# Layer 2 of a four-layer kernel: attention units with two score memories, fixed PSUM banks by task, cross attention by pair element, a q stack in halves

## The chip, the cores and the metric

One core of a Trainium2 chip runs the whole program. The metric is device time in microseconds (us). The kernel before took 923.22 us (median of three runs, 922.77 to 926.25). The execution that the profiler recorded took 927.33 us, of which 925.4 us lie between the first and the last instruction (the span).

## The reference, cut to what matters

The input is 8 sequences of 128 rows by 256 channels with a context of the same shape. Four layers follow one another.

```
x = L0(x, ctx)                         # non-local block: 1x1 convolutions, batch norm
x = L1(x, ctx)                         # 16 heads of depth 8 over 256 positions, masked softmax,
                                       # mean and standard deviation of the values, instance norm
# L2: a transformer block, 16 heads of depth 16 over 128 positions
q, k, v = split(layernorm(x) @ w_qkv + b_qkv)
x = x + attention(q, k, v, self_mask) @ w_ao + b_ao
q = layernorm(x) @ w_q + b_q ;  k, v = split(ctx @ w_kv + b_kv)
x = x + attention(q, k, v, cross_mask) @ w_co + b_co
x = x + gelu(layernorm(x) @ w1 + b1) @ w2 + b2
x = L3(x, ctx)                         # recurrent block: token shift, five mixes, a scan, a gated MLP
# attention: s = (q @ k.T / 4) * mask - 10000 * (1 - mask); softmax(s) @ v, head by head
```

Everything of layer 2 is in float32.

## The kernel before, in words

The sequences are worked on in four pairs. Layers 0 and 1 of a pair are stage A, layers 2 and 3 are stage B. The program runs stage A of pair 0 alone, then three loop trips, each with stage A of pair `it` and stage B of pair `it - 1` interleaved, then stage B of pair 3 alone (`trips`). Each engine has its own generator for each stage, which yields the name of a phase before the work of that phase. `order()` makes one list out of the phases of both stages: `PHASES_B` in its order, and after the phases that `AMONG` names so many of stage A's. Every engine walks this one list, so the order of the work on each engine is written out by hand, and an engine never passes an instruction that waits.

Stage A uses the four PSUM banks `PA`, stage B the four banks `PB`. `WARM` adds matmuls without use (a 128x256 bf16 product with `ident`, L1038) after named phases on TensorE; there is one table for each of the four cases (first stage A, last stage B, and both stages of the loop).

Attention of layer 2 works in four units: unit 0 and 1 are self attention of the two sequences of the pair, unit 2 and 3 cross attention. A unit runs like this:
- scores: TensorE writes eight heads into two banks and eight into the other two (L1252); `half_at(u, i)` says which two, and alternates by unit;
- VectorE scales and masks a bank into the score memory `SM` (L864); GpSimd adds the fill of the masked places (L466, four per unit); VectorE takes the negated maxima (L870);
- ScalarE does 16 exponentials with their sums (L593);
- TensorE transposes the 16 heads in three parts (L1261: eight, four and four heads) back into the banks that the scores had; VectorE copies the first and third part out, ScalarE the second (L892, L599). `PT2` is the same memory as `SM`;
- TensorE multiplies with the values (L1274), ScalarE and VectorE scale by the reciprocal sums (L889, L601, L605, L820), TensorE projects (L1214), and VectorE adds the residual into `X3` (L825).

There is one score memory, one `NMX2`, `RS2` and `RR2`, one `KT` and one `V2`. The scores of unit 1 follow when unit 0's products are done. Between unit 1 and unit 2 stand, for both sequences together, keys and values of the context (L1192, L1206), layer norm (`ln(1)`: statistics L794, ScalarE's square root L553, VectorE's reciprocal L802, L804, transposes L1185, L558 and L809), and the query (L1199, L854, L580).

Layer 1 of stage A needs its queries and keys in three bf16 parts stacked along partitions. VectorE splits them (L685 to L688), and the SP queue writes them to DRAM and reads them back stacked (keys L404, L412; queries L417, L420, three DMAs out and three in for both sequences). The score matmuls of stage A are L1108, each followed by a maximum on VectorE (L723), 16 for each sequence; the first waits for all the stacks. The second pass over the scores, with exponentials, is L1134 and L543.

Of the kernel before, what the change touches and what calls it, by code (L numbers as in the profile page):

```python
# [41 lines left out]
STACK_DMAS = 1 + 2 * NSPLIT  # L42
# [20 lines left out]
CHAIN = {"dve_a": 32, "dve_b": 25, "act_b": 2}  # L63


def four_layers(nc, x, ctxt, kv_mask, self_mask, cross_mask, cols, rows, wa, ww_t, theta_w, wh, wo, w_ff1, w_ff2,
                w3, maa_w1, maa_w2, td_w1, td_w2, sel, gather, out):
    with ExitStack() as stack:
# [19 lines left out]
        q_dram = nc.dram_tensor("q_parts", (NSPLIT, D1, H1, PAIR * N), BF16, kind="Internal").ap()  # L88
# [49 lines left out]
        QS = sb("QS", [P, H1, PAIR * N], BF16)  # L138
# [27 lines left out]
        KT = AREA_B[:, 1024:1536].rearrange("p (c n) -> p c n", c=2)  # L166
        SM = AREA_B[:, 2048:4096].rearrange("p (h k) -> p h k", h=H2)
# [54 lines left out]
        k_out, q_out, mask_out = sem("k_out", K_SLOTS * 16), sem("q_out", NSPLIT * 16), sem("mask_out", 16)  # L222
# [31 lines left out]
        p_tr, p_out_dve, p_out_act = sem("p_tr", 12), sem("p_out_dve", 8), sem("p_out_act", 4)  # L254
# [134 lines left out]
        def sp_stage_a(sp, it):  # L391
# [168 lines left out]
        def act_stage_b(act, it):  # L560
            for a in range(2):
# [21 lines left out]
                if a == 0:  # L583
                    yield from keys()
# [866 lines left out]
```

## Time and profile before

| what | value |
|---|---|
| median of three runs | 923.22 us |
| the profiled execution | 927.33 us |
| its span | 925.4 us |
| stage A of pair 0 alone | 0 to 113.5 us |
| the three loop trips | 113.5 to 323.7, to 530.4, to 737.3 us |
| stage B of pair 3 alone | 737.3 to 925.4 us |
| TensorE busy, useless matmuls among them | 727.9 us |
| VectorE, ScalarE, GpSimd busy | 544.5, 341.1, 128.2 us |
| mean granted TensorE clock | 0.882 |

The stretches are cut at the first statistics of layer 2 (L794) of each pair. Busy time is the time in which an engine runs at least one instruction; the granted clock is 1.00 at 2.4 GHz and 0.50 at 1.2 GHz. A loop trip has the work of a stage A and of a stage B.

### The profile page before, as it was taken

The page shows a single profiled execution, that of the slowest core. Times are in us where ns is not written, and L with a number is a line of the kernel's source. Part 1 is how long each engine was busy: PE and PEld are TensorE (multiplying, and loading weights), DVE is VectorE, ACT ScalarE, POOL GpSimd, SP SyncE. Part 2 cuts the span into 40 slices and gives each one's busy share as a digit, 9 for nine tenths or more (in the row PEclk, how much of TensorE's full clock was granted, in tenths as well). Part 3 has the DMA queues.
Part 4 walks back from the last instruction along what each step waited for, and adds up shares of the span by engine and source line. Part 5 has one row for each costly group of instructions (what it writes and reads, how often), then busy time and mean ns, then how long its engine had stood idle before and what let it go on. Part 6 is the DMA issues. An engine that isn't in the chain of part 4 may idle for free.

```text
span 925.4 us, 13202 instructions
## 1 busy us (share of the span) xinstructions
PE 727.9 (79%) x4830; PEld 527.2 (57%) x4830; DVE 544.5 (59%) x1089; ACT 341.1 (37%) x934; POOL 128.2 (14%) x116
## 2 busy tenths in 40 slices
PE   6187687778897677988897587778897788798885
PEld 4123365656465465767465475657465676576664
DVE  3194365677468465678478465677468545532564
ACT  2004544533542245543542254543542244542111
POOL 5000022220201022220201022220201022310200
PEclk9657876999999786889999876999999899989989
DMA  2580032000000133000000132000000000000000
GB/s 84 127 352 3 14 95 69 1 3 4 1 1 7 37 73 79 1 4 3 1 1 7 39 81 69 1 3 4 1 1 7 12 1 1 1 1 1 0 1 12
DMA packets 13618, 27.82 MB, mean 30 GB/s; under 512 B 2557, under 2 KB 11821, under 8 KB 12461
## 3 DMA queue, kind: packets, MB, share of 16 engines
q1 hardware_dynamic: 9200, 16.80, 7.7%
q10 hardware_dynamic: 3648, 9.55, 2.8%
q8 instruction: 43, 0.70, 0.3%
q0 software_dynamic: 704, 0.59, 0.3%
q14 instruction: 23, 0.18, 0.1%
HBM read 21.41 MB, written 5.51 MB: 29 GB/s over the span
## 4 chain that ended last, share of the span: by engine, by line
PE 37%; issue 27%; DVE 21%; POOL 7%; ACT 4%; DMA 3%; SPq 1%; ACTq 0%; DVEq 0%; POOLq 0%
POOL AREA_B L466 6%; PE PB L1206 6%; PE PB L1192 5%; DVE MX L723 4%; PE PB L1357 3%; PE PB L1288 3%; PE PA L1148 3%; PE PA L1134 2%; DVE AREA_B L956 2%; PE PA L1038 2%; PE PB L1346 2%; DVE AREA_B L950 1%; DVE XI L975 1%; ACT AREA_B L593 1%; ACT AREA_A L543 1%
## 5 line engine op out<-in xcount | busy, mean ns | idle before, releaser
L1038 PE MATMUL PA<-ident 128*128 128x256 bf16 x802 | 117.4, 295 | 32.9 <-issue 11.6
L593 ACT ACTIVATE AREA_B<-AREA_B,NMX 128x128 f32<-128x128 f32 x256 | 99.0, 388 | 97.8 <-DVE NMX L870 97.8
L1038 PEld LDWEIGHTS PA<-ident 128*128 128x128 bf16 x802 | 82.7, 105 | 58.1 <-issue 21.0
L543 ACT ACTIVATE AREA_A<-PA 128x512 f32<-128x512 f32 x128 | 71.1, 595 | 67.6 <-PE PA L1134 66.7
L723 DVE TENSOR_REDUCE MX<-PA 128x2 f32<-128x512 f32 x128 | 79.9, 680 | 26.2 <-PE PA L1108 26.2
L466 POOL TENSOR_TENSOR AREA_B<-AREA_B,SFILL 128x512 f32<-128x512 f32 x32 | 39.8, 1263 | 303.5 <-DVE AREA_B L864 303.5
L1108 PE MATMUL PA<-KS,QS 96*128 96x256 bf16 x256 | 50.9, 322 | 24.7 <-DMA QS<-q_parts 19.6
L1261 PE MATMUL PB<-ident,AREA_B 128*128 128x128 f32 x256 | 47.6, 338 | 24.6 <-ACT AREA_B L593 24.5
L870 DVE TENSOR_REDUCE NMX<-AREA_B 128x4 f32<-128x512 f32 x64 | 43.6, 685 | 36.6 <-POOL AREA_B L466 36.6
L466 POOL TENSOR_TENSOR AREA_B<-AREA_B,CFILL 128x512 f32<-128x512 f32 x32 | 39.9, 1268 | 137.8 <-DVE AREA_B L864 137.8
L1134 PE MATMUL PA<-QS,KS 128*128 128x256 bf16 x256 | 48.8, 296 | 12.6 <-ACT AREA_A L543 9.8
L1261 PEld LDWEIGHTS PB<-ident,AREA_B 128*128 128x128 f32 x256 | 37.8, 176 | 33.8 <-ACT AREA_B L593 31.8
L1108 PEld LDWEIGHTS PA<-KS,QS 96*128 96x128 bf16 x256 | 23.0, 107 | 46.2 <-issue 22.1
L593 ACT ACTIVATION_READ_ACCUMULATOR AREA_B<-AREA_B,NMX 128x1 f32 x256 | 47.8, 187 | 0.0
L471 POOL TENSOR_TENSOR AREA_B<-AREA_B,LNT 128x512 f32<-128x512 f32 x16 | 20.0, 1268 | 181.3 <-DVE AREA_B L926 180.6
L1134 PEld LDWEIGHTS PA<-QS,KS 128*128 128x128 bf16 x256 | 19.1, 101 | 43.7 <-ACT AREA_A L543 36.4
L762 DVE COPY OT<-PA 128x256 f32<-128x256 f32 x32 | 13.3, 423 | 50.7 <-PE PA L1148 50.5
L1252 PE MATMUL PB<-AREA_B 32*128 32x128 f32 x512 | 40.8, 309 | 2.5 <-DVE X L825 2.5
L1252 PEld LDWEIGHTS PB<-AREA_B 32*128 32x128 f32 x512 | 34.9, 209 | 10.5 <-issue 5.6
L956 DVE TENSOR_TENSOR_SCAN AREA_B<-WS,AREA_B 128x256 f32<-128x256 f32 x64 | 39.0, 671 | 0.3
L1274 PE MATMUL PB<-AREA_B,V 128*32 128x128 f32 x512 | 38.3, 297 | 0.0
L864 DVE SCALAR_TENSOR_TENSOR AREA_B<-PB,CMASK 128x512 f32<-128x512 f32 x32 | 20.6, 685 | 26.6 <-PE PB L1252 26.6
(227 smaller groups left out, 1346.3 us busy)
## 6 DMA issues: line engine op xcount, KB each, us to landing
KS<-k_parts SPq DMA_DIRECT2D x12, 384.0 KB
QS<-q_parts SPq DMA_DIRECT2D x12, 384.0 KB
k_parts<-AREA_A SPq DMA_DIRECT2D x20, 128.0 KB, 2.4
W<-in_w_ff_dram ACTq DMA_DIRECT2D x2, 1024.0 KB, 11.4
W<-in_w_dram ACTq DMA_DIRECT2D x1, 2048.0 KB, 16.7
q_parts<-AREA_A SPq DMA_DIRECT2D x12, 128.0 KB, 2.4
WH<-in_wh_dram ACTq DMA_DIRECT2D x1, 1536.0 KB, 6.5
CTX<-in_ctxt_dram SPq DMA_DIRECT2D x4, 256.0 KB, 2.8
```

The costliest lines, as they stand in the source:

```text
L466: nc.gpsimd.tensor_tensor(SM[:, hs, :], SM[:, hs, :], fill.unsqueeze(1).to_broadcast([P, 4, C]), ALU.add).then_inc(sc_filled, 1)
L543: nc.scalar.activation(PT[:, u % (2 * G), :, :], PA[:, u % 2, :], ACT.Exp).then_inc(t_exp, 1)
L593: last = nc.scalar.activation(SM[:, h, :], SM[:, h, :], ACT.Exp, bias=NMX2[:, h:h + 1], accum_out=RS2[:, n:n + 1])
L723: v.tensor_reduce(MX[:, b, :, h], PA[:, u % 3, :].rearrange("p (q k) -> p q k", q=2), AX.X, ALU.max).then_inc(s_max, 1)
L956: last = v.tensor_tensor_scan(ST3[:, e, j, :], WS[:, e, :, :].rearrange("p b t -> p (b t)"), KV3[:, j, :, :].rearrange("p b t -> p (b t)") ...
L1038: nc.tensor.matmul(to, pattern[:, 0:128], pattern, start=True, stop=True)
L1108: last = mm(PA[:, u % 3, q * N:(q + 1) * N], QS[0:K_SCORES, h, o:o + 128], KS[0:K_SCORES, h, b * N:(b + 1) * N], start=True, stop=True)
L1134: last = mm(PA[:, u % 2, k * N:(k + 1) * N], KS[:, h, o:o + 128], QS[:, h, b * N:(b + 1) * N], start=True, stop=True)
L1192: last = mm(PB[:, bank, e * T:(e + 1) * T], w(c, e), src(c), start=(c == 0), stop=(c == 1))
L1206: last = mm(PB[:, bank, b * N:(b + 1) * N], src(c, b), w(c), start=(c == 0), stop=(c == n - 1))
L1252: last = mm(PB[:, g, t * C:(t + 1) * C], QT[32 * g:32 * g + 32, t, b * C:(b + 1) * C], KT[32 * g:32 * g + 32, t // 2, b * C:(b + 1) * C], ...
L1261: last = tr(PB[:, h // 4, (h % 4) * C:(h % 4 + 1) * C], SM[:, h, :], ident[:, :])
```

## The change

- There are two score memories (`SM[u % 2]`, the second in a new `AREA_C` that `K3`, `V3`, `G3` and `RUK` of layer 3 share), and two each of `NMX2`, `RS2`, `RR2`, `KT` and `V2`. GpSimd clears the second `V2` in each trip.
- PSUM banks of stage B go by task: 0 and 1 are for scores (only the second half of unit 0 uses 2 and 3), 2 for the transposes, 3 for the products and the projection. The transposes go four heads at a time through bank 2, the first part copied out by ScalarE, three by VectorE.
- One written list `ATTENTION` replaces the nested loops: the scores of unit 1 stand before the exponentials of unit 0, keys and values of the context stand among unit 0, and layer norm and query of the cross attention are done for each sequence by itself, so that unit 2 starts before unit 1 has ended.
- This norm uses no square root of ScalarE: GpSimd adds epsilon (one column) and raises to the power of -0.5.
- The q stack goes through DRAM in two halves, one for each sequence; the scores of stage A wait for their own half.
- `AMONG` and `WARM` are new tables. The written counts of useless matmuls go from 116 to 123 (first stage A), 409 to 247 (last stage B), 75 to 24 and 201 to 121 (loop, stage A and B).

```diff
-        for a in range(2):
-            PHASES_B += layer_ln(a) + [("q", a), ("kv", a)] if a == 0 else [("ln", 1), ("kv", 1), ("hat", 1), ("q", 1)]
-            for u in (2 * a, 2 * a + 1):
-                PHASES_B += [("score", u, 0)] + ([("tail", u - 1)] if u % 2 else []) + [("score", u, 1), ("exp", u, 0), ("exp", u, 1)]
-                PHASES_B += [("norm", u)] + [("turn", u, n) for n in range(3)] + [("ctx", u, 0), ("ctx", u, 1)]
-            PHASES_B += [("tail", 2 * a + 1)]
+        ATTENTION = [("score", 0, 0), ("score", 0, 1), ("max", 0, 0), ("score", 1, 0), ("exp", 0, 0), ("exp", 0, 1),
+                     ("move", 0), ("exp", 0, 2), ("exp", 0, 3), ("kv", 1), ("max", 0, 1), ("turn", 0, 0), ("turn", 0, 1),
+                     ("score", 1, 1), ("turn", 0, 2), ("sums", 0), ("max", 1, 0), ("turn", 0, 3), ("ctx", 0, 0),
+                     ("exp", 1, 0), ("max", 1, 1), ("ctx", 0, 1), ("exp", 1, 1), ("turn", 1, 0), ("tail", 0), ("move", 1),
+                     ("exp", 1, 2), ("res", 0), ("norm", 0), ("turn", 1, 1), ("hat", 1, 0), ("turn", 1, 2), ("exp", 1, 3),
+                     ("query", 0), ("sums", 1), ("turn", 1, 3), ("score", 2, 0), ("ctx", 1, 0), ("ctx", 1, 1), ("tail", 1),
+                     ("max", 2, 0), ("exp", 2, 0), ("res", 1), ("norm", 1), ("score", 2, 1), ("exp", 2, 1), ("hat", 1, 1),
+                     ("turn", 2, 0), ("max", 2, 1), ("move", 2), ("query", 1), ("turn", 2, 1), ("exp", 2, 2),
+                     ("score", 3, 0), ("exp", 2, 3), ("turn", 2, 2), ("ctx", 2, 0), ("sums", 2), ("max", 3, 0),
+                     ("turn", 2, 3), ("score", 3, 1), ("exp", 3, 0), ("ctx", 2, 1), ("exp", 3, 1), ("turn", 3, 0),
+                     ("tail", 2), ("max", 3, 1), ("move", 3), ("exp", 3, 2), ("turn", 3, 1), ("exp", 3, 3), ("turn", 3, 2),
+                     ("res", 2), ("sums", 3), ("turn", 3, 3), ("ctx", 3, 0), ("ctx", 3, 1), ("tail", 3), ("res", 3)]
+        PHASES_B += layer_ln(0) + [("q", 0), ("kv", 0)] + ATTENTION
...
-        AMONG = ((2, ('ln', 0)), (1, ('hat', 0)), (1, ('exp', 0, 0)), (1, ('norm', 0)), (1, ('turn', 0, 2)),
-                 (3, ('hat', 1)), (1, ('score', 2, 0)), (1, ('score', 2, 1)), (1, ('exp', 2, 0)), (1, ('norm', 2)),
-                 (1, ('turn', 2, 1)), (2, ('turn', 2, 2)), (1, ('ctx', 2, 0)), (2, ('score', 3, 0)), (2, ('score', 3, 1)),
-                 (1, ('norm', 3)), (1, ('turn', 3, 1)), (2, ('turn', 3, 2)), (1, ('ctx', 3, 0)), (3, ('ln', 2)),
...
+        AMONG = ((2, ('ln', 0)), (1, ('hat', 0)), (2, ('score', 0, 1)), (1, ('score', 1, 0)), (2, ('exp', 1, 3)),
+                 (3, ('sums', 1)), (1, ('turn', 1, 3)), (1, ('ctx', 1, 0)), (1, ('ctx', 1, 1)), (1, ('hat', 1, 1)),
+                 (3, ('max', 2, 1)), (2, ('query', 1)), (2, ('score', 3, 0)), (1, ('max', 3, 0)), (2, ('score', 3, 1)),
+                 (1, ('exp', 3, 0)), (2, ('turn', 3, 1)), (1, ('sums', 3)), (1, ('turn', 3, 3)), (2, ('ctx', 3, 0)),
+                 (1, ('ln', 2)), (3, ('hat', 2)), (3, ('ff', 0)), (1, ('ff', 2)), (3, ('ff', 3)), (1, ('ln', 3)),
...
+            for b in range(PAIR):
+                for part in range(NSPLIT):
+                    sp.dma_start(q_dram[b, part].rearrange("d h n -> h d n"),
+                                 QKP[:, 0, part, b * N:(b + 1) * N]).then_inc(q_out[b], 16)
+            for b in range(PAIR):
+                sp.wait_ge(q_out[b], due(q_out[b], it, NSPLIT * 16))
+                for i in range(NSPLIT):
+                    sp.dma_start(QS[NSPLIT * D1 * i:NSPLIT * D1 * (i + 1), b, :, :],
+                                 q_dram[b].rearrange("s d h n -> (s d) h n")).then_inc(q_in[b], 16)
...
+                elif phase[0] == "norm":
+                    b = phase[1]
+                    pool.wait_ge(ln_var, due(ln_var, it, 2 + b))
+                    nc.gpsimd.tensor_tensor(VEP[:, b:b + 1], BMV[:, b, 1:2], eps[:, :], ALU.add).then_inc(var_eps, 1)
+                    pool.wait_ge(var_eps, due(var_eps, it, b + 1))
+                    nc.gpsimd.tensor_tensor(RSD[:, b:b + 1], VEP[:, b:b + 1], minus_half[:, :], ALU.pow).then_inc(ln_rsd, 1)
...
+                if kind == "score":
+                    i, bank = phase[2], banks_at(u, phase[2])
...
+                    if (u, i) == (0, 1):
+                        pe.wait_ge(v2_ready, due(v2_ready, it, 1))
+                    elif (u, i) == (1, 0):
+                        pe.wait_ge(sc_masked, due(sc_masked, it, 2))
+                    elif i:
+                        pe.wait_ge(sc_masked, due(sc_masked, it, 4 * u + 2))
...
+                elif kind == "hat":
+                    b = phase[2]
+                    pe.wait_ge(ln_hat, due(ln_hat, it, 2 + b))
+                    pe.wait_ge(sc_masked, due(sc_masked, it, 8 + 4 * b))
```

## Rows read from the trace of the kernel before

**Rows 1.** The page: busy time by engine.

```profile
PE 727.9 (79%) x4830; PEld 527.2 (57%) x4830; DVE 544.5 (59%) x1089; ACT 341.1 (37%) x934; POOL 128.2 (14%) x116
```

**Rows 2.** Busy time by stretch, with granted clock and DMA: stage A alone, trip two, stage B alone.

```profile
0.00:113.50 113.50, 69.98 (x446) 35.55 (x446) 49.66 (x107) 26.05 (x48) 11.68 (x14) 0.76 0.37 116
...
323.70:530.40 206.70, 167.82 (x1109) 124.20 (x1109) 134.85 (x271) 84.27 (x232) 30.15 (x27) 0.89 0.10 23
...
737.30:925.40 188.10, 153.12 (x1057) 120.64 (x1057) 89.92 (x172) 62.16 (x191) 26.09 (x21) 0.95 0.01 4
```

**Rows 3.** The same view: attention of the last stage B and of trip two.

```profile
747.37:823.99 76.62, 62.10 (x563) 48.78 (x563) 37.96 (x68) 37.16 (x150) 19.94 (x16) 0.96 0.00 1
337.55:417.87 80.32, 66.45 (x509) 51.81 (x509) 53.89 (x99) 39.35 (x154) 20.96 (x17) 0.81 0.20 41
```

**Rows 4.** The same view: feed-forward of layer 2 in trip two, then alone.

```profile
417.90:442.30 24.40, 20.07 (x114) 16.15 (x111) 19.54 (x46) 6.98 (x13) 0.00 (x0) 1.00 0.01 3
...
825.00:843.00 18.00, 16.87 (x88) 14.08 (x87) 2.21 (x7) 6.78 (x12) 0.00 (x0) 1.00 0.00 1
```

**Rows 5.** The same view: layer 3 alone, then in trip two.

```profile
843.20:925.40 82.20, 63.27 (x339) 48.53 (x336) 44.38 (x80) 12.94 (x21) 6.15 (x5) 0.92 0.01 4
441.20:530.40 89.20, 68.87 (x423) 46.41 (x422) 54.21 (x107) 32.37 (x55) 9.19 (x10) 0.94 0.04 12
```

**Rows 6.** Groups of instructions, 749 to 824 us: busy, mean ns, idle before.

```profile
L1038 PE MATMUL PA<-ident 128*128 128x256 bf16 x189 | 26.5, 284 | 4.3 <-DVE X L825 3.1 <-DVE AREA_B L854 1.2
L593 ACT ACTIVATE AREA_B<-AREA_B,NMX 128x128 f32<-128x128 f32 x64 | 24.8, 388 | 25.8 <-DVE NMX L870 25.8
```

**Rows 7.** VectorE's groups in the same stretch, shapes kept apart.

```profile
L892 DVE COPY AREA_B<-PB 128x1024 f32<-128x1024 f32 x4 | 4.9, 1215 | 0.0
L892 DVE COPY AREA_B<-PB 128x512 f32<-128x512 f32 x4 | 2.8, 692 | 1.8 <-PE PB L1261 1.8
```

**Rows 8.** The chain of waits, 749 to 824 us: start, us, what.

```profile
748.58 0.70 DVE AREA_B L864
749.35 2.50 POOL AREA_B L466 x2
...
755.26 3.20 ACT AREA_B L593 x16
...
772.18 3.19 ACT AREA_B L593 x16
...
789.38 1.11 PE PB L1252 x19
...
803.52 1.11 PE PB L1252 x16
...
810.70 2.03 PE PB L1252 x16
...
815.55 3.20 ACT AREA_B L593 x16
818.79 0.66 PE PB L1261 x4
819.45 1.00 PE PB L1274 x16
...
822.41 1.14 PE PB L1214 x4
```

**Rows 9.** ScalarE in order of time, 776 to 792 us.

```profile
777.95 1.28 ACT L553 ACT_TABLE_LOAD   x1
781.73 0.30 ACT L553 ACTIVATE SDV<-BMV,eps 128x2 f32<-128x2 f32 x1 [2.50 <-DVE BMV L798]
```

**Rows 10.** VectorE's maxima of stage A in trip two's attention, 338.8 to 417.9 us.

```profile
L723 DVE TENSOR_REDUCE MX<-PA 128x2 f32<-128x512 f32 x19 | 12.0, 680 | 0.0
```

**Rows 11.** Stage A alone: who ended a wait of L1108; the SP queue's q issues.

```profile
  DMA QS<-q_parts: 19.6, 1
...
25.54 1.83 SPq L417 DMA_DIRECT2D q_parts<-AREA_A  x3
35.31 1.11 SPq L420 DMA_DIRECT2D QS<-q_parts  x3
```

**Rows 12.** GpSimd in order of time at the start; then the fills' durations (min/median/max).

```profile
0.38 0.10 POOL L1442 MEMSET const-float32-0.0<- 128x1 f32 x1 [0.38 <-issue]
...
L466 POOL TENSOR_TENSOR AREA_B<-AREA_B,CFILL x32: 1262/1267/1276, 174.7 to 814.8; 128x512 f32<-128x512 f32 x32
```

More of the change, by code:

```diff
@@ L41 @@
 K_SCORES = ROW_MAX
-STACK_DMAS = 1 + 2 * NSPLIT
+STACK_DMAS = 1 + NSPLIT
 K_SLOTS = 2 * NSPLIT - 1
@@ L199, in four_layers @@
         R3 = sb("R3", [P, 2, T])
-        K3 = sb("K3", [P, 2, T])
-        V3 = sb("V3", [P, 2, T])
-        G3 = sb("G3", [P, 2, T])
+        K3, V3, G3, RUK = (AREA_C[:, k * 2 * T:(k + 1) * 2 * T].rearrange("p (e t) -> p e t", e=2) for k in range(4))
         S0 = sb("S0", [P, 2, PAIR, D3])
-        RUK = sb("RUK", [P, 2, T])
         EX3 = RUK
@@ L221, in four_layers @@
         state_in = sem("state_in", PAIR * 2 * 16)
-        k_out, q_out, mask_out = sem("k_out", K_SLOTS * 16), sem("q_out", NSPLIT * 16), sem("mask_out", 16)
+        k_out, mask_out = sem("k_out", K_SLOTS * 16), sem("mask_out", 16)
+        q_out, q_in = ([sem(f"q_{way}{b}", NSPLIT * 16) for b in range(PAIR)] for way in ("out", "in"))
         stack_in = sem("stack_in", STACK_DMAS * 16)
@@ new lines, in keys @@
+            def keys(a, bank):
+                act.wait_ge(kp_mm, due(kp_mm, it, a + 1))
+                for c in range(2):
+                    last = nc.scalar.activation(KT[a][:, c, :], PB[:, bank, c * T:(c + 1) * T], ACT.Identity,
+                                                bias=cv(("bk_self", "bk_cross")[a], c))
+                last.then_inc(kt_ready, 1)
+            yield from act_ln(act, it, 0, "ln1_s", "ln1_b")
+            yield ("q", 0)
+            act.wait_ge(qp_mm, due(qp_mm, it, 2))
@@ new lines, in act_stage_b @@
+            for par in range(2):
+                last = nc.scalar.activation(QT[:, 2 + par, :], PB[:, 1, 0:T], ACT.Identity, scale=cv("parity", par),
+                                            bias=cv("bq_self", 2 + par))
+            last.then_inc(qt_ready_act, 1)
+            yield ("kv", 0)
+            keys(0, 2)
+            for phase in ATTENTION:
+                yield phase
+                kind, u = phase[:2]
+                if kind == "exp":
+                    g = phase[2]
+                    act.wait_ge(sc_nmax, due(sc_nmax, it, 4 * u + g + 1))
+                    for h in range(4 * g, 4 * g + 4):
+                        n = head_at(h)
+                        last = nc.scalar.activation(SM[u % 2][:, h, :], SM[u % 2][:, h, :], ACT.Exp, bias=NMX2[u % 2][:, h:h + 1],
+                                                    accum_out=RS2[u % 2][:, n:n + 1])
+                    last.then_inc(sc_exp, 1)
+                elif kind == "move":
+                    act.wait_ge(p_tr, due(p_tr, it, 4 * u + 1))
+                    nc.scalar.activation(PT2[u % 2][:, 0:4, :], PB[:, 2, :], ACT.Copy).then_inc(p_out_act, 1)
+                elif kind == "sums":
@@ new lines, in values @@
+            def values(a, bank):
+                dve.wait_ge(vp_mm, due(vp_mm, it, a + 1))
+                for par in range(2):
+                    pair_of = lambda x: x.rearrange("p b (h r d) -> p b h r d", r=2, d=D2)[:, :, :, par, :]
+                    bias = rv(("bv_self", "bv_cross")[a]).unsqueeze(1).to_broadcast([P, PAIR, N])
+                    to = V2[a][:, :, :, par * D2:(par + 1) * D2].rearrange("p b (h r) d -> p b h r d", r=2)[:, :, :, par, :]
+                    last = v.tensor_tensor(to, pair_of(PB[:, bank, :].rearrange("p (b n) -> p b n", b=PAIR)), pair_of(bias), ALU.add)
+                last.then_inc(v2_ready, 1)
@@ new lines, in dve_stage_b @@
+            dve.wait_ge(wb_in, 16 * 14)
+            yield from ln(0, X2, ("ln1_s", "ln1_b"), lambda: add_bias(0, X2, "b_ao"))
+            yield ("q", 0)
+            dve.wait_ge(cross_in, due(cross_in, it, 16))
+            v.tensor_scalar(CFILL[:, :, :], CMASK[:, :, :], -1.0, 10000.0, ALU.add, ALU.mult)
+            step(v.tensor_scalar(SFILL[:, :], SMASK[:, :], -1.0, 10000.0, ALU.add, ALU.mult))
+            dve.wait_ge(qp_mm, due(qp_mm, it, 1))
+            for par in range(2):
+                last = v.tensor_scalar(QT[:, par, :], PB[:, 0, 0:T], cv("parity", par), cv("bq_self", par), ALU.mult, ALU.add)
```

474 lines of the change are left out of this document (226 added, 248 removed), and 11 rows, old and new, of the table WARM.

## The prediction, before the changed kernel ran

> **What bounds the kernel now.** I read the page first, then busy time by stretch, then the groups of instructions and the chain of waits inside layer 2. The page has no engine that is full without help: TensorE is busy 79% of the span, but a part of that is useless matmuls, and VectorE has 59% [rows 1]. By stretch, stage B alone takes 188.1 us and a loop trip, which holds a stage A as well, 206.7 us [rows 2]; stage A alone has 49.7 us of VectorE work and 113.5 us of time. So a loop trip costs only 18.6 us more than stage B by itself: stage B is a chain of latencies, and stage A fits into its holes. What shortens stage B's chain shortens every trip, until the holes are too few for stage A's work.
>
> Attention is the part the change touches. Alone it takes 76.6 us, from the first score matmul to the last residual, with VectorE busy 38.0, ScalarE 37.2 and GpSimd 19.9; in trip two it takes 80.3 us with VectorE busy 53.9 [rows 3]. Alone no engine is over half full apart from TensorE, and 26.5 of TensorE's 62.1 us are the useless L1038 [rows 3, 6]. ScalarE stands still 25.8 us for the maxima [rows 6]: each unit goes scores, mask, fill, maxima, exponentials, transposes, products, one after the other, with one score memory. The chain of waits shows these very pieces in turn [rows 8].
>
> **Attention, last stage B (alone).** I walk the new list with the durations of before, from t = 0 at the first score matmul. Eight heads of scores take 1.11 us on TensorE, a mask 0.70 on VectorE (two in about 1.3), two fills 2.50 on GpSimd [rows 8], a maximum about as long as a mask, an exponential 0.40 with its sum (eight take 3.20), four transposes 0.66, a half of the products 1.00, a projection 1.14 [rows 8], a copy of four heads 0.6 to 0.7 [rows 7].
> - Unit 0: masks end at 2.5 and 3.8, the four fills at 7.0, its exponentials run from 4.5. ScalarE must move the first transposed bank between the second and third group (`move`), which waits for TensorE behind the context's keys and values: exponentials end at 12.2 (before: 755.26 + 3.20 - 747.37 = 11.1 [rows 8]). Unit 0 alone gains nothing.
> - Unit 1: its first scores are at 2.6, its second at 9.8, its exponentials begin at 13.9 and end at 23.5, with unit 0's tail, norm and query among them. Before they ended at 772.18 + 3.19 - 747.37 = 28.0 [rows 8].
> - Unit 0's residual ends at 18.8, statistics 19.5, GpSimd 20.5, normalised and transposed 21.4, query 24.3. Unit 2's scores start at 24.4, where before they start at 42 (789.38 less 747.37) [rows 8].
> - Unit 2: exponentials from 29.3 to 38.8, with a hole while norm and query of sequence 1 go by. Unit 3: from 39.8 to about 47. From the last exponential to the last residual it took 5.2 us (815.55 + 3.20 to 823.99) [rows 3, 8]. That ends at 52.2.
> I add 2.3 us, about 0.05 us for each of some 45 handovers that I rounded away, and take 54.5. The gain is 76.6 - 54.5 = 22 us. Floor: ScalarE's 37.2 us plus 4.5 ahead and 5.2 behind, 47, a gain of 30. The other end is a walk in which unit 3 isn't overlapped, a gain of 12.
>
> Parts of this that I cost at nothing: the two table loads for the square root and back (1.28 us each) go, but the first ended at 779.23 and its square root waited for the statistics until 781.73 [rows 9], so it was hidden. VectorE copies three banks of four heads where it copied eight heads in 1.2 and four in 0.7 [rows 7]: the same time in three pieces. GpSimd's clearing of the second `V2` is 1024 columns; between a 0.10 us clearing of one column and a 1.27 us fill [rows 12] it is hidden before the first fill; without that cover 1.3 us per trip.
>
> GpSimd's two one-column operations are new to the trace. Bounds are 0.10 and 1.27 us each [rows 12]; for the pair I took 1.0 in all (0.2 to 2.5), nearer the small one. They are on the path twice a trip, in place of 0.30 on ScalarE [rows 9] and a short reciprocal; 1.5 us more would cost up to 3 us a trip, 12 in all.
>
> **Attention in a loop trip.** Stage A's share has to go in. AMONG puts 32 phases of stage A before layer norm 2, where it had 26: the value and query projections go right behind unit 0's scores and the maxima of stage A behind unit 1 and later. (1) The projections stand ahead of unit 0's exponentials on ScalarE, TensorE and VectorE: TensorE projects, ScalarE copies, TensorE multiplies, VectorE adds, ScalarE adds, TensorE projects, ScalarE copies. By the walk ScalarE's first exponential moves from 4.5 to 9.1, and unit 0 ends 4.5 us later. (2) Then 25 maxima of 0.63 us (12.0 / 19) [rows 10] and one reduction of 1.9 us, 17.6 us on VectorE. Alone VectorE has 54.5 - 38.0 = 16.5 us of holes; I let a third of the 17.6 fall into them and put 11.7 on the path. Sum: 54.5 + 4.5 + 11.7 = 70.7 us, against 80.3: 9.6 us gained. Check by fullness: VectorE's 53.9 us plus 6 more maxima make 57.7 us, 82% of 70.7, where it had 67% of 80.3 [rows 3]. At 92% the stretch is 63 us, a gain of 17; at 75% it is 77, a gain of 3.
>
> Feed-forward has 11 phases of stage A where it had 16. In trip two it took 24.4 us against 18.0 alone, with TensorE busy 20.1 [rows 4]: it is bound by TensorE, and five score pairs fewer give 5 x 0.4 = 2 us. Layer 3 took 89.2 us in the trip against 82.2 alone [rows 5]; its phases are moved about (more of stage A under the scans), worth 1 us (-2 to +4). What lies before the first scores is left alone. Per trip 9.6 + 2 + 1, rounded to 13; three trips 39 us (9 to 66).
>
> **The q stack in halves.** Alone, the first L1108 waits 19.6 us for the loads of QS [rows 11]. The writes go out at 25.54, the loads at 35.31 [rows 11], and the first matmul at 44.76, so 1.2 MB of loads take 9.4 us. Half of them are enough for sequence 0: 4.7 us, of which I take 4.6. The queue now issues six writes instead of three, 1.83 us more on SP [rows 11], behind which the loads wait; but the writes landed at the end of the keys' loads in any case. Ends: -7 and +2 us. In the loop the loads lie under attention. The weights' DMAs now wait for the second half, at about the same time as before.
>
> **Sum.** 4.6 + 39 + 22 = 65.6 us off the profiled span of 925.4: 859.8 us, and 1.9 us around it make 861.7. The median of the runs shown is 0.44% below the profiled execution (923.22 against 927.33), so I forecast 858 us.
>
> **TensorE's clock.** Useless matmuls drop by 63 to 124 in the tables of attention. In attention the granted clock was 0.96 alone with 189 of them and 0.81 in trip two, where the first two units have none [rows 3, 6]. I take the clock as it was: the fillers go where real work comes closer together. The same 16 score matmuls took 1.11 us at 2.4 GHz and 2.03 at 1.2 GHz [rows 8], 83% more.
> The Trainium skill (TensorE: Matmul & The Clock Gate, "Loop structure matters more than you think") says that matmuls stay at the full clock when groups follow each other closely, and that a wait before each group lets it fall. By that rule the new list, still waiting for maxima at each group with fewer fillers, would lose what rival 2 below states; by the rows it stays near 0.9.
>
> **Rivals.**
> 1. *Stage A fills the holes.* The loop trips don't get shorter, as VectorE, ScalarE and TensorE are walked in one written order and stage A's phases now stand in the chain. For: the 4.5 us above and the 3 us end of the range. Against: VectorE had only 67% in that stretch. Time: 858 + 39 = 897 us.
> 2. *TensorE at the half clock*, the one that ends on the other side. TensorE's pieces on layer 2's chain are a quarter of 75 us alone, 19.5 us; at 1.2 GHz they grow by 83%, 16 us in each of four attentions, and feed-forward (16.9 us busy in 18.0, [rows 4]) by 14: 120 us if all of layer 2 ran so, 978 us. It is slower than before from 57% of layer 2's time at the half clock. In trip two's attention the share is 38% (0.81) already. Against: TensorE has the same work in less time.
> 3. *The overlap is better than my walk*, VectorE at 92% in the loop and ScalarE at its floor alone: 858 - 22 - 8 = 828 us.
> 4. *The overlap isn't had:* a wait on bank 2, which all transposes share, or on the residual before the products of the next unit, serves the units one by one. Only the halves of q and five phases of feed-forward remain: about 910 us. For: each transpose part waits for the copy of the last. Against: a copy is 0.7 us against 1.6 us of exponentials for four heads.
>
> **Chances.** Forecast (842 to 878) 0.58; rival 1 0.15; rival 3 0.15; rival 4 0.07; rival 2 0.05, of which it ends over the bound in 0.03. The range of 8 in 10 is 832 to 895. A change of 0.5% is what a measurement can tell here: faster by more 0.94, within 0.03, slower 0.03.
>
> **What would show it.** Unit 0's first score matmul to the last residual: 54 us alone, 71 in trip two. ScalarE's idle time before L593 in the last attention falls from 25.8 to under 10 us. The first L1108 at 40 us. Unit 2's scores about 24 us after unit 0's. Clock in trip two's attention at 0.8 or over. Feed-forward 22 us. The forecast is wrong if the loop trips stay over 203 us, or if the last stage B takes over 175 us.

## The result, and the profile after

The median went from 923.0 to 863.4 us (four runs of each, 857.9 to 867.8 after the change), a ratio of 0.934 with a 95% interval of 0.929 to 0.938. The forecast was 858 us with a range of 832 to 895. The profiled execution took 867.0 us and spans 865.3, against 925.4 before, 60.1 us less. In a later set of runs the same kernel ran again ("again" below): 860.1 us, ratio 0.929 (0.925 to 0.933), with a profiled span of 853.7.

The page of the changed kernel, part 1, answers to [rows 1]: TensorE has 300 instructions fewer and VectorE 33 more.

```profile
PE 687.4 (79%) x4530; PEld 487.4 (56%) x4530; DVE 553.6 (64%) x1122; ACT 341.5 (39%) x940; POOL 138.6 (16%) x136
```

Busy time by stretch of the changed kernel (from:to and length, then busy us and count for PE, PEld, DVE, ACT and POOL, the granted clock, DMA share, GB/s): stage A alone, then the last attention and trip two's attention [rows 3], trip two's feed-forward [rows 4], and the two parts of layer 3 in trip two, cut at ln 4's statistics [rows 5].

```profile
0.00:107.66 107.66, 67.86 (x453) 34.89 (x454) 49.23 (x108) 26.39 (x48) 11.73 (x14) 0.80 0.40 122
...
711.37:764.30 52.93, 46.31 (x447) 35.48 (x447) 39.50 (x76) 35.18 (x150) 21.42 (x20) 1.00 0.01 2
...
322.38:391.21 68.83, 55.03 (x486) 42.49 (x486) 60.39 (x113) 38.17 (x154) 22.57 (x21) 0.95 0.21 48
...
391.21:412.15 20.94, 17.95 (x94) 14.37 (x91) 15.44 (x39) 10.14 (x16) 0.00 (x0) 1.00 0.01 3
...
412.15:487.31 75.16, 62.57 (x364) 40.67 (x364) 47.42 (x89) 26.57 (x47) 9.28 (x10) 0.89 0.01 3
487.31:503.89 16.58, 9.45 (x57) 7.62 (x57) 6.25 (x18) 5.25 (x7) 0.95 (x1) 0.96 0.17 52
```

The same view of the kernel before, cut at the same two places of layer 3 in trip two:

```profile
441.88:510.19 68.31, 58.30 (x366) 38.17 (x366) 45.32 (x85) 27.12 (x48) 9.19 (x10) 0.95 0.01 3
510.19:530.36 20.17, 10.50 (x58) 8.24 (x56) 8.21 (x21) 5.25 (x7) 0.00 (x0) 0.90 0.13 43
```

To be seen: attention fell from 76.6 to 52.9 us alone and from 80.3 to 68.8 in trip two, and its clock rose in both. Layer 3's first part in the trip grew by 6.9 us, and its second part gave 3.6 back.

The groups of ScalarE in the last attention (busy us, mean ns, then idle time ahead of them) answer to L593 of [rows 6]: 25.8 us of waiting for maxima became 5.5 and 0.4.

```profile
L596 ACT ACTIVATE AREA_C<-AREA_C,NMX 128x128 f32<-128x128 f32 x32 | 12.4, 390 | 0.4 <-DVE NMX L872 0.3
L596 ACT ACTIVATE AREA_B<-AREA_B,NMX 128x128 f32<-128x128 f32 x32 | 12.4, 390 | 5.5 <-DVE NMX L872 5.5
```

### The profile page after: what moved, and what is told of

Its sections match the earlier page's. It is cut to its first block, busy times and chain, and to the rows that moved or that the text cites. A ratio compares the mean times of both kernels' runs of the same rounds, so it can differ in the third digit from the quotient of the medians.

```text
span 865.3 us, 12814 instructions
## 1 busy us (share of the span) xinstructions
PE 687.4 (79%) x4530; PEld 487.4 (56%) x4530; DVE 553.6 (64%) x1122; ACT 341.5 (39%) x940; POOL 138.6 (16%) x136
## 4 chain that ended last, share of the span: by engine, by line
PE 49%; DVE 23%; issue 16%; ACT 5%; POOL 4%; DMA 2%; ACTq 0%; DVEq 0%; SPq 0%; POOLq 0%
PE PB L1229 7%; PE PB L1215 5%; DVE MX L740 4%; PE PA L1171 4%; PE PB L1333 3%; PE PB L1402 3%; PE PA L1157 3%; PE PB L1391 3%; PE PB L1295 2%; PE PB L1353 2%; PE PB L1266 2%; POOL AREA_C L471 2%; PE PB L1303 2%; DVE XI L994 2%; PE PA L1131 1%
## 5 line engine op out<-in xcount | busy, mean ns | idle before, releaser
L1058 PE MATMUL PA<-ident 128*128 128x256 bf16 x463 | 69.3, 293 | 22.9 <-issue 11.8
L1131 PE MATMUL PA<-KS,QS 96*128 96x256 bf16 x256 | 51.5, 317 | 21.5 <-DMA QS<-q_parts 15.6
L1058 PEld LDWEIGHTS PA<-ident 128*128 128x128 bf16 x463 | 46.5, 105 | 38.3 <-issue 21.8
L1157 PE MATMUL PA<-QS,KS 128*128 128x256 bf16 x256 | 50.0, 305 | 12.4 <-ACT AREA_A L554 9.8
L596 ACT ACTIVATE AREA_B<-AREA_B,NMX 128x128 f32<-128x128 f32 x128 | 49.4, 390 | 13.3 <-DVE NMX L872 13.2
L596 ACT ACTIVATE AREA_C<-AREA_C,NMX 128x128 f32<-128x128 f32 x128 | 49.5, 389 | 3.2 <-DVE NMX L872 2.3
L1131 PEld LDWEIGHTS PA<-KS,QS 96*128 96x128 bf16 x256 | 22.4, 105 | 42.3 <-DVE MX L740 21.2
L975 DVE TENSOR_TENSOR_SCAN AREA_B<-WS,AREA_B 128x256 f32<-128x256 f32 x64 | 38.9, 670 | 0.3
L1171 PE MATMUL PA<-AREA_A,VV 128*32 128x256 f32 x512 | 38.0, 422 | 0.0
L1281 PE MATMUL PB<-ident,AREA_B 128*128 128x128 f32 x128 | 23.5, 313 | 12.0 <-DVE AREA_B L839 4.8
L1333 PE MATMUL PB<-LNT,W 128*128 128x256 f32 x128 | 31.2, 397 | 0.8 <-DVE LNT L826 0.4
L1229 PE MATMUL PB<-W,XI 128*128 128x256 f32 x32 | 14.5, 633 | 19.7 <-DVE XI L997 19.7
L1391 PE MATMUL PB<-AREA_C,SEL 128*128 128x256 f32 x128 | 29.6, 381 | 0.6 <-ACT R L653 0.6
L1229 PE MATMUL PB<-W,AREA_B 128*128 128x256 f32 x128 | 28.7, 382 | 1.1 <-ACT AREA_B L628 1.1
## 6 DMA issues: line engine op xcount, KB each, us to landing
W<-in_w_ff_dram ACTq DMA_DIRECT2D x2, 1024.0 KB, 11.7
```

Source lines behind the costliest of these rows:

```text
L596: last = nc.scalar.activation(SM[u % 2][:, h, :], SM[u % 2][:, h, :], ACT.Exp, bias=NMX2[u % 2][:, h:h + 1], accum_out=RS2[u % 2][:, n:n + 1])
L1058: nc.tensor.matmul(to, pattern[:, 0:128], pattern, start=True, stop=True)
L1131: last = mm(PA[:, u % 3, q * N:(q + 1) * N], QS[0:K_SCORES, b, h, q * 128:(q + 1) * 128], KS[0:K_SCORES, h, b * N:(b + 1) * N], start=True ...
L1157: last = mm(PA[:, u % 2, k * N:(k + 1) * N], KS[:, h, o:o + 128], QS[:, b, h, :], start=True, stop=True)
L1171: last = mm(PA[32 * g:32 * g + 32, 2 + t % 2, 0:N], VV[:, 2 * b + k, VC * hh:VC * hh + 32], PT[:, (b * H1 + hh) % (2 * G), k, :], start=(k ...
L1229: last = mm(PB[:, bank, b * N:(b + 1) * N], src(c, b), w(c), start=(c == 0), stop=(c == n - 1))
```

## The experiments

All times below are of the device; each ratio is to the kernel before, run in the same set, with its 95% interval, from five or six runs of the kernel. Besides "again", seven kernels ran, in two sets: `tail`, `projlate` and `nofill` beside "again", and `x2late`, `warm3`, `qwhole` and `serial` beside one another.

**The reference.** 

> The changed kernel, unaltered, on the chip of the runs beside it, as their reference. Every theory: 858 to 868 us, a ratio of 0.929 to 0.938 to the kernel before; in the loop, layer 3's first part (statistics of ln 3 to statistics of ln 4) 75 to 78 us a trip, attention 69 to 71.

Measured: 860.1 us, ratio 0.929 (0.925 to 0.933), runs from 854.2 to 862.3. Trip two's layer 3 took 75.1 and 16.3 us and attention 68.8: the growth of layer 3 is there again. What the two profiled executions of this one kernel disagree on shows in the loop. First its three trips in the execution with the span of 865.3 us, then in that with 853.7:

```profile
107.66:308.41 200.75, 163.73 (x1058) 116.47 (x1058) 137.52 (x278) 86.19 (x235) 33.74 (x33) 0.89 0.11 27
308.41:503.89 195.48, 157.59 (x1058) 114.93 (x1058) 137.77 (x279) 84.93 (x234) 32.80 (x32) 0.92 0.10 24
503.89:701.38 197.49, 163.66 (x1058) 117.13 (x1058) 137.60 (x279) 83.76 (x233) 31.83 (x31) 0.89 0.09 20
```

```profile
109.04:304.69 195.65, 157.50 (x1058) 114.86 (x1058) 137.84 (x278) 86.25 (x235) 33.78 (x33) 0.92 0.11 27
304.69:498.87 194.18, 157.33 (x1058) 114.87 (x1058) 137.82 (x278) 84.97 (x234) 32.84 (x32) 0.92 0.10 24
498.87:690.62 191.75, 157.41 (x1058) 114.93 (x1058) 137.85 (x278) 83.67 (x233) 31.89 (x31) 0.92 0.09 20
```

The counts of TensorE are equal, VectorE and ScalarE are busy equally long, and TensorE is busy 6.2 us longer in the trips with a granted clock of 0.89. The loop takes 593.7 us in the one and 581.6 in the other, 12.1 of a difference of 11.6 between the spans (stage A alone gave 1.4 back, the last stage B took 0.9 more), and it arose in the trips at the lower clock or next to them. A difference of some us between two profiled executions is therefore weighed with their clock.

**Layer 3's order.** The missed stretch came first. In `tail`, AMONG has its old entries from ('ff', 3) on:

```diff
-  (3, ('ff', 3)), (1, ('ln', 3)), (4, ('hat', 3)), (3, 'tx'), (1, ('mix', 0)), (1, ('mix', 1)), (3, ('mix', 2)),
-  (1, ('mix', 3)), (2, ('mix', 4)), ... (1, 'wo'))
+  (2, ('ff', 3)), (1, ('ln', 3)), (5, ('hat', 3)), (1, 'xi'), (2, 'tx'), (1, ('mix', 0)), (2, ('mix', 2)),
+  (2, ('mix', 3)), (1, ('mix', 4)), ... (1, ('ln', 4)))
```

> The changed kernel, but AMONG's entries from ('ff', 3) on are those of before: stage A's phases go into layer 3 where they went, and attention keeps its new list. Theory P (layer 3 got longer in the loop because of where stage A's phases now stand in it, in front of the mixes and ahead of ln 4's statistics): its first part falls from 75-78 us back to 69-70, its second part grows from 14.5-17 to 17-20; net 3 to 5 us a trip, 853 us where the unaltered kernel takes 863 (848 to 857). Rival C (TensorE's clock: the tables of useless matmuls have fewer of them in layer 3, and the clock is at its lower level around the first mixes): first part stays at 75 to 78 us, total 860 to 866. Rival T (work only moved between the parts): first part back to 69, but second part and feed-forward longer by as much, total within 2 us.

Measured: 851.4 us, ratio 0.921 (0.917 to 0.925). Against "again" in the same set that is 8.7 us of median less, and the two intervals don't overlap: `tail` beats both kernels. Layer 3 of trip two, in four stretches of one view (ln 3's statistics to shortly ahead of the first copy of TX; to the last addition of mix 4; to 8.3 us ahead of ln 4's statistics; up to these). First the changed kernel, then `tail`; of the kernel before only the first two stretches are shown, last.

```profile
412.15:420.65 8.50, 5.64 (x18) 3.07 (x19) 4.08 (x13) 4.80 (x8) 0.00 (x0) 0.60 0.00 0
420.65:433.00 12.35, 12.35 (x76) 6.14 (x74) 4.38 (x11) 5.67 (x11) 4.26 (x4) 0.86 0.01 1
433.00:479.00 46.00, 39.10 (x258) 27.25 (x256) 33.25 (x54) 15.48 (x27) 5.01 (x7) 1.00 0.02 4
479.00:487.31 8.31, 5.49 (x16) 4.21 (x16) 5.71 (x13) 0.63 (x1) 0.00 (x0) 0.61 0.00 0
```

```profile
407.90:416.40 8.50, 5.61 (x20) 3.05 (x20) 4.09 (x13) 5.89 (x10) 0.00 (x0) 0.60 0.00 0
416.40:425.85 9.45, 9.45 (x72) 4.95 (x72) 4.19 (x11) 4.48 (x9) 4.42 (x4) 1.00 0.00 0
425.85:469.00 43.15, 39.89 (x260) 27.27 (x258) 30.24 (x52) 16.13 (x28) 4.83 (x7) 1.00 0.02 5
469.00:477.31 8.31, 4.55 (x13) 3.68 (x14) 6.80 (x12) 0.63 (x1) 0.00 (x0) 0.61 0.00 0
```

```profile
441.88:450.38 8.50, 5.51 (x24) 2.83 (x24) 4.09 (x13) 5.88 (x10) 0.00 (x0) 0.80 0.00 0
450.38:458.90 8.52, 8.52 (x68) 4.59 (x68) 4.19 (x10) 4.48 (x9) 4.41 (x4) 1.00 0.01 2
```

The second line of each is the point. Between TX and mix 4 TensorE is busy in every microsecond, so whatever of stage A is put there is paid in full: 8.5 us for 68 matmuls before, 12.4 for 76 with the change, 9.5 for 72 in `tail`. A part of the 12.4 is the clock, which is 0.86 there and 1.00 in the other two: 12.35 x 0.14 = 1.7 us of the 3.8 between the changed kernel and the one before (an estimate from these rows). The second piece is at the end of the first part. VectorE in order of time there (start, us, line), in the changed kernel:

```profile
483.36 0.69 DVE L1003 SCALAR_TENSOR_TENSOR X<-PB,X 128x512 f32<-128x512 f32 x1 [1.27 <-PE PB L1229]
485.14 0.69 DVE L796 TENSOR_TENSOR X<-X,PA 128x512 f32<-128x512 f32 x1 [1.08 <-PE PA L1193]
485.86 0.69 DVE L797 TENSOR_TENSOR X<-X,PA 128x512 f32<-128x512 f32 x1
486.58 0.69 DVE L798 TENSOR_TENSOR X<-X,MF 128x512 f32<-128x512 f32 x1
487.31 0.75 DVE L811 BATCH_NORM_STATS2 BST<-X 128x6 f32<-128x256 f32 x2
```

and in `tail`:

```profile
476.58 0.69 DVE L1003 SCALAR_TENSOR_TENSOR X<-PB,X 128x512 f32<-128x512 f32 x1 [1.27 <-PE PB L1229]
477.31 0.75 DVE L811 BATCH_NORM_STATS2 BST<-X 128x6 f32<-128x256 f32 x2
```

Stage A's last phase x2 (L796 to L798, with a wait of 1.1 us ahead of it) stands between the residual L1003 and the statistics: 3.95 us from one to the other in place of 0.73. So theory P holds for the place: the first part came back from 75.2 us to 69.4. Rival C holds in part. The table of useless matmuls is the same in both kernels, so it isn't the cause, but some of what the place costs is clock, as the second line shows. P fails in size. The second part is 20.4 us, longer than P allowed, so layer 3 in trip two gained 2.0 us (91.74 to 89.79) and not 3 to 5, and attention, which wasn't touched, took 71.0 us at a clock of 0.88 instead of 68.8 at 0.95. Over the three trips of the two profiled executions layer 3 is 6.0 us shorter in `tail` than in "again" and attention 6.8 us longer, and the loop takes 581.6 us in both. The 4.4 us between their spans (849.3 and 853.7) lie in stage A alone and in the last stage B, where the edit changes nothing. So the 8.7 us are shown by the medians and not by these profiles. The single runs say a little more, as each has its mean clock: at 0.906 the changed kernel took 858.7 and 861.5 us and `tail` 851.0 and 854.0; near 0.914 they took 854.2 and 855.5 against 850.4. At equal clock some 4 to 8 us are left, so the difference isn't the clock alone. In which stretch they arise isn't shown.

**Only x2.** `x2late` moves that one phase:

```diff
-  (2, 'og'), (1, 'wo'))
+  (2, 'og'), (1, ('ln', 4)))
```

> The changed kernel, but stage A's last phase x2 (three additions on VectorE) stands behind ln 4's statistics, as before the change, and not ahead of them; nothing else moves. In the kernel tail, where all of layer 3's phases stand as before, layer 3's first part took 69.4 us in trip two instead of 75.1, its second part 20.4 instead of 16.3. Theory X (x2 makes up the difference between the two parts and is not what costs time): first part 72, second part 19.5, sum 91.5 as in the changed kernel; ratio 0.927 to 0.931. Rival Y (x2 ahead of the statistics is the loss): sum 88 to 89 us a trip, ratio 0.919 to 0.923.

Measured: 856.8 us, ratio 0.926 (0.922 to 0.930). That ratio is theory X's own (0.927 to 0.931) but for 0.001, and `warm3`, the nearest thing to the changed kernel in the same set, has 0.927. The interval overlaps with those of "again" and of `tail` alike, so these runs show no gain from moving x2 alone, and can't exclude one of a few us. Its profiled execution was its longest (870.7 us), so its rows aren't compared.

**TensorE's clock in layer 3.** `warm3` adds useless matmuls to the loop's table:

```diff
-  ('hat', 2): 10, ('hat', 3): 11,
+  ('hat', 2): 16, ('hat', 3): 17,
```

> The changed kernel with 6 more useless matmuls in each of two places of the loop's table: behind ln 2's and behind ln 3's transposes (16 and 17 in place of 10 and 11; before the change there were 16 and 14). Rival C (in the loop, layer 3 lost time because TensorE's clock is at its lower level around the first mixes, 0.50 to 0.78 in 12 of the 16 us behind ln 3's statistics): clock there 0.9 or more, layer 3's first part 72 to 73 us instead of 75.1, ratio 0.919 to 0.924. Theory P (order of stage A's phases in layer 3): first part 75 us or more, ratio 0.927 to 0.935.

Measured: 859.1 us, ratio 0.927 (0.923 to 0.931); trip two's layer 3 again 75.0 us at a clock of 0.89. But this kernel didn't test its rival. Its feed-forward has six more matmuls (100 instead of 94) where the clock was at 1.00 already, and in layer 3 the count is 364 in both kernels: behind ln 3's transposes the loop issues none, since stage A holds the spare bank there (`spare[0]` is None). The kernel before had none there either, with 11.88 us of feed-forward and all 68.3 of layer 3's first part free of L1038. So its result is one more measurement of the changed kernel, the rival that more useless matmuls would raise the clock there is untested, and `tail` says only that another order raises it with the same table.

**Projections behind unit 0.** `projlate`:

```diff
-  (2, ('score', 0, 1)), (1, ('score', 1, 0)),
+  (2, ('turn', 0, 1)), (1, ('sums', 0)),
```

> The changed kernel, but stage A's value and query projections stand after unit 0's first transposes (bt and y behind ('turn', 0, 1), q behind ('sums', 0)) and no longer ahead of unit 0's exponentials. Theory of the prediction (they delay unit 0's exponentials by the 5.7 us between 4.3 alone and 10.0 in trip two, and this delay is on the path): the first exponential of trip two is at 5 us, attention in the loop 66 us instead of 70, total 12 us less than the unaltered kernel, about 851. Rival (their time is only moved to another place of the same chain): first exponential at 5 us, attention within 1 us of 70, total 860 to 866. Second rival (stage A's scores, which wait for q, come late and the maxima crowd into fewer holes): attention 72 or more, total 868 or more.

Measured: 875.6 us, ratio 0.948 (0.943 to 0.952), 15.5 us over "again". The second rival is right in its numbers, but what the trace shows isn't its mechanism. In trip two ScalarE's first exponential started 4.3 us behind the first score matmul, as in the last stage and not at 10.0 as in "again", so the projections do delay unit 0's exponentials, as the walk had it. But attention became 75.3 us. VectorE in order of time in `projlate`:

```profile
336.66 0.24 DVE L880 RECIPROCAL RR<-RS 128x16 f32<-128x16 f32 x1
338.31 0.43 DVE L702 CAST AREA_A<-AREA_A 128x512 bf16<-128x512 f32 x1 [1.42 <-ACT AREA_A L528]
338.77 0.69 DVE L703 TENSOR_TENSOR AREA_A<-AREA_A 128x512 f32<-128x512 f32 x1
339.50 0.43 DVE L704 CAST AREA_A<-AREA_A 128x512 bf16<-128x512 f32 x1
339.97 0.69 DVE L705 TENSOR_TENSOR AREA_A<-AREA_A 128x512 bf16<-128x512 f32 x1
340.58 1.27 DVE L872 TENSOR_REDUCE NMX<-AREA_C 128x4 f32<-128x512 f32 x2
```

The query projection's four steps, and a wait of 1.4 us for ScalarE, now stand ahead of unit 1's maxima (L872 on AREA_C), whose scores were filled by 338.1. Unit 1's first maxima come 22.6 us behind the first score matmul (18.1 in "again"), and unit 2's scores at 37.7 us instead of 31.1. The rival had stage A's maxima crowding into fewer holes; they start 6.4 us later than in "again", like unit 2, so what is late is layer 2's own chain. The delay of unit 0's exponentials is the cheaper place, since unit 1 wouldn't need ScalarE earlier: its second scores stand at 15.0 us with the projections early and at 14.7 with them late.

**Fewer useless matmuls in attention.** `nofill` takes those of attention out of both tables of stage B, 60 and 48 as written.

> The changed kernel without the useless matmuls in layer 2's attention, in both tables of stage B (66 of 97 in the last stage B's attention and feed-forward stretch, 31 in each trip's). Theory (TensorE is close to full in the new attention, so the clock holds without them, and they stand in front of real work): clock in the last attention 0.95 or more, attention within 1 us, total 858 to 866. Rival (the useless matmuls hold the clock): in the last attention the clock falls to 0.8 or less and the attention takes 56 to 60 us instead of 52.9; in the loop trips clock 0.85 or less, attention 73 to 76 instead of 69 to 71; total 875 to 885.

The profile shows what is left of them, first in "again" (trip two's attention and the last one), then in `nofill`, where the same line of the program is L1038; the nine in trip two are those of stage A's table:

```profile
317.64:386.47 68.83, 5.04 (x31) 2.98 (x32) 0.95 0.21 48
700.61:753.55 52.94, 9.57 (x67) 5.99 (x68) 1.00 0.01 1
```

```profile
319.83:390.31 70.48, 1.48 (x9) 0.89 (x10) 0.88 0.20 47
707.17:765.07 57.90, 0.65 (x6) 0.68 (x7) 0.88 0.01 1
```

Its attention in trip two and in the last stage B:

```profile
319.83:390.31 70.48, 56.02 (x464) 42.93 (x464) 60.23 (x114) 38.16 (x154) 22.57 (x21) 0.88 0.20 47
707.17:765.07 57.90, 45.01 (x387) 35.22 (x387) 39.80 (x76) 35.30 (x150) 21.39 (x20) 0.88 0.01 1
```

Measured: 862.5 us, ratio 0.932 (0.929 to 0.935), within the interval of "again". The whole hides what the last attention shows. Alone, the clock fell from 1.00 to 0.88 and the attention grew from 52.9 to 57.9 us, as the rival had it in time, not in depth. In trip two the clock fell from 0.95 to 0.88, for 1.7 us, and the three attentions of the loop are 6.4 us longer together than in "again". But that is no more than the changed kernel does by itself: in its first execution the three are only 3.2 us shorter than in `nofill`, and in `warm3`, which keeps all useless matmuls, trip three's attention took 71.7 us at 0.88. So in the loop no effect is shown. The rival's 875 us were priced too high: the profiled spans are 10.2 us apart (863.9 and 853.7), but "again" was a short execution, and the medians differ by 2.4. By the Trainium skill (TensorE: Matmul & The Clock Gate, "Loop structure matters more than you think") matmuls that follow each other stay at the full clock, and a long wait for a DMA ahead of each lets it fall. The waits of the last attention are for other engines, and it agrees in kind: 0.88 with 6 useless matmuls in the waits and 1.00 with 67.

**The halves of q without the early start.** `qwhole`:

```diff
-  if h == 0:
-      pe.wait_ge(q_in[b], ...)
+  if u == 0:
+      pe.wait_ge(q_in[0], ...)
+      pe.wait_ge(q_in[1], ...)
```

> The changed kernel, but the first scores of stage A wait for both halves of QS, so that the halves have two writes and two loads but no early start. Theory (the early start is worth 4 us in stage A alone and nothing in the loop): the first stage A score matmul at 44.5 us or later instead of 40.6, stage A alone 4 us longer than in the changed kernel, loop trips unchanged, ratio 0.932 to 0.936. Rival (the gain in stage A alone came from the granted clock, which was 0.78 in place of 0.72): stage A alone within 1.5 us of the changed kernel, ratio 0.928 to 0.931.

Measured: 864.8 us, ratio 0.934 (0.930 to 0.937). Who ended a wait of the first scores of stage A alone, in "again" and then in `qwhole`:

```profile
  DMA QS<-q_parts: 15.9, 1
```

```profile
  DMA QS<-q_parts: 18.5, 1
```

The first score matmul stands at 43.6 us instead of 41.6, and stage A alone takes 111.2 us instead of 109.0. But "again" is the slowest of its kind here. Stage A alone is the same program in the changed kernel and in all the others of this section: in these eight profiled executions the first score matmul stands at 38.9 to 41.6 us and the stretch takes 106.2 to 109.0, on average 107.3. So the early start is worth 2.2 to 5.0 us, and 3.9 on average, which is the theory's 4; the rival, with at most 1.5, is excluded. Without it the first score matmul still stands 1.1 us earlier than before (44.8) and the stretch is 2.3 us shorter (113.5), and why isn't shown: the loads go out at 35.0 us, where they went out at 35.3 [rows 11].

**Unit by unit.** `serial` keeps the two score memories, the banks and the split norms, and writes ATTENTION in the order of units:

```diff
-  ("score", 0, 0), ("score", 0, 1), ("max", 0, 0), ("score", 1, 0), ("exp", 0, 0), ("exp", 0, 1), ("move", 0), ...
+  ("score", 0, 0), ("score", 0, 1), ("max", 0, 0), ("exp", 0, 0), ("exp", 0, 1), ("move", 0), ("exp", 0, 2), ...
+  ("ctx", 0, 1), ("tail", 0), ("res", 0), ("norm", 0), ("score", 1, 0), ("score", 1, 1), ("max", 1, 0), ...
```

> The changed kernel with attention's phases put back unit by unit: the second score memory, the banks by task, the split norms and queries stay, but no phase of a unit stands before the last product of the unit ahead of it. Stage A's phases keep their sequence and go behind the same phases, sorted into the new order. Theory (the interleaved order is the gain, the memories only allow it): attention alone 74 to 78 us instead of 52.9, in the loop 79 to 84 instead of 69; 22 + 3 x 12 us longer, ratio 0.99 to 1.00. Rival (most of the gain comes from the second memory and the split norm, which free the engines by themselves): attention alone 58 to 68 us, ratio 0.945 to 0.975.

Attention in trip two and alone, then ScalarE's groups in the latter:

```profile
352.36:458.50 106.14, 70.44 (x500) 51.73 (x500) 61.49 (x114) 37.99 (x154) 22.86 (x21) 0.73 0.14 31
810.32:895.87 85.55, 56.62 (x448) 42.24 (x448) 38.94 (x77) 35.24 (x150) 21.63 (x20) 0.78 0.00 1
```

```profile
L585 ACT ACTIVATE AREA_B<-AREA_B,NMX 128x128 f32<-128x128 f32 x32 | 12.4, 388 | 10.5 <-DVE NMX L861 10.5
L585 ACT ACTIVATE AREA_C<-AREA_C,NMX 128x128 f32<-128x128 f32 x32 | 12.3, 388 | 14.0 <-DVE NMX L861 14.0
```

Measured: 1002.2 us, ratio 1.084 (1.081 to 1.088), outside both expectations. With the same memories and the same 448 matmuls alone, the written order makes the difference between 52.9 and 85.6 us: the maxima are waited for 24.5 us again, and the clock is 0.78. So in this order the memories gain nothing. The 67 useless matmuls are there too, at a clock of 0.78 where the interleaved order has 1.00. It isn't a measure of the old order, though: the kernel before put unit 1's scores ahead of unit 0's projection, which `serial` doesn't, and took 76.6 us.

## Why the prediction was right, and where it wasn't

The forecast of 858 us is 5.4 us under the first median and 2.1 under the second, with one step of the sum missed and others making up for it: that it came so close is in part luck. Layer 3's 12 to 18 us on the wrong side were paid for by 8 to 11 more than forecast from attention in the loop, and by smaller surpluses nearly everywhere else. By the steps of the sum, in us against the span of 925.4: forecast, then the changed kernel's two profiled executions (spans 865.3 and 853.7). The loop's three terms of the forecast add to 37.8, which the sum rounded up to 39.

| step | forecast | first | again |
|---|---|---|---|
| stage A alone (q in halves) | -4.6 | -5.8 | -4.5 |
| attention, three trips | -28.8 | -36.4 | -39.6 |
| feed-forward, three trips | -6 | -7.5 | -9.2 |
| layer 3, three trips | -3 | +15.1 | +8.8 |
| ahead of the scores, three trips | 0 | -1.2 | -2.1 |
| last stage B | -22 | -24.2 | -25.1 |

- **Attention alone** was walked to 54.5 us and took 52.9. Unit 2's scores stood at 23.2 us (walked: 24.4), the last exponentials ended at 47.7 (47). The two one-column operations of GpSimd, taken at 1.0 us for the pair, took 0.19 and 0.56.
- **Attention in the loop** gained 11.5 to 13.1 us a trip in the first execution, where 9.6 were forecast. In trip two, which the sum was made for, it took 68.8 us against 70.7, and 1.6 of these 1.9 us are those of the walk alone. What stage A adds to the attention was forecast as 16.2 us and is 15.9: the projections move ScalarE's first exponential by 5.7 us (4.3 alone, 10.0 in trip two) where the walk had 4.6, and that leaves some 10 for the maxima where the sum had 11.7. That split is by subtraction, and `projlate` shows that the first term isn't a delay that can be saved. VectorE was busy 60.4 us, where the check by fullness had 57.7. The rest of the surplus is the choice of trip two as the measure: the attentions of trips one and three took 82.9 us each before, not 80.3.
- **Feed-forward** gave 2.5 to 3.1 us a trip where 2 were forecast. In trip two the ten score matmuls fewer are there (L1108 22 before, L1131 12 after, 3.4 and 1.6 us), but so are twelve useless ones fewer (20 and 8), which the sum didn't have.
- **The clock** rose to 1.00 alone and 0.95 in trip two (0.90 in trip three of the first execution), from 0.96 and 0.81 [rows 3], where "as it was" had been taken. Rival 2 was on the wrong side; `nofill` shows that the remaining useless matmuls are still needed alone.
- **The halves of q** gave 4.5 to 5.8 us by the stretch, where 4.6 were forecast, and by `qwhole` most of it comes from the early start that it was put down to.
- **Layer 3 in the loop is the step that failed.** The prediction put it at 1 us gained a trip, with ends of -2 and +4 in gain, from "more of stage A under the scans", and never walked it. It lost 3 us a trip in the trips at the better clock (91.5 against 88.5 in trip two) and 3.3 to 6.1 in the first execution. Two places are shown by rows: eight more matmuls between TX and mix 4, where TensorE has no hole, at a clock of 0.86 in place of 1.00, for 3.8 us together (1.7 of them the clock), and x2 ahead of ln 4's statistics, for 3.2, which the second part gives back by being 3.6 shorter. `tail` brings 2.9 of the 3.8 back, and `x2late` showed no gain from x2's place alone.
- Rival 1 (stage A fills the holes) named the mechanism for attention, and there it didn't come; it came in layer 3, to which the phases had been moved. Rival 4 is excluded: ScalarE's idle time ahead of its exponentials alone fell to 5.9 us. Rival 3's surplus in the loop's attention was had by a third to a half (7.6 and 10.8 of 22 us; VectorE at 88% where it wanted 92%), and layer 3 took that back.
- Two figures of the prediction don't follow from its own numbers, and nothing hangs on either: the upper end of the loop's gain is 3 x (17 + 2 + 4) = 69 us and not 66, and rival 2 is slower than before from 65 of its 120 us, which is 54% and not 57%.

What stays open: in which stretch the 8.7 us between `tail` and the changed kernel arise, and how much of them the clock brings that follows from the order. A second set of runs of `tail`, one with only the mixes' phases moved, and one with more matmuls in the holes that the profile shows weren't tried.

## What to carry to other kernels

When work is interleaved by a written list, walk each stretch into which phases are moved, not only the one that the change is about: a stretch in which one engine is busy all the time (TX to mix 4) takes nothing for free, however many holes the stage has on average. A second buffer is worth what the order makes of it, here between 52.9 and 85.6 us with the same buffers. And a delay that can be seen at the start of a stage (4 us at the first exponential) may still be the cheapest place, until one has looked at who would wait instead.

## What the runs showed of the chip that was not expected

- One kernel's executions differ by their granted clock at equal instruction counts: trip one took 195.7 us at 0.92 and 200.8 at 0.89, trip three 191.8 and 197.5. The kernel before does it too: beside "again" its eleven runs went from 919.4 to 931.4 us at mean clocks between 0.877 and 0.892, though the first four lay within 922.7 and 926.3.
- Fewer useless matmuls went with a higher clock, when the real ones came closer: some 190 of them in the last attention and 0.96 before, 67 and 1.00 after, 6 and 0.88 in `nofill`, and 67 and 0.78 where `serial` writes the real ones unit by unit.
- GpSimd raises one column to a power in 0.56 us and adds to it in 0.19; clearing 128x1024 takes it 0.95. Rows of the last attention, the clearing's with its shortest, median and longest duration:

```profile
L478 POOL TENSOR_TENSOR RSD<-VEP,minus_half 128x1 f32<-128x1 f32 x2 | 1.1, 553 | 0.2
L476 POOL TENSOR_TENSOR VEP<-BMV,eps 128x1 f32<-128x1 f32 x2 | 0.4, 190 | 6.8 <-DVE BMV L897 6.8
```

```profile
L462 POOL MEMSET AREA_B<- x4: 950/951/952, 107.7 to 701.5; 128x1024 f32 x4
```
